# Swin block on one core: softmax sums made by the values' own matmuls, their inverses made by way of DMA, the MLP half a unit later

## The chip, the cores and the metric

One core of a Trainium2 chip runs the whole program in one launch. The metric is the device time of one execution in microseconds (us). The engines are TensorE (PE, with its weight loads shown apart as PEld), VectorE (DVE), ScalarE (ACT), GpSimd (POOL) and SyncE (SP), which here only issues DMAs. Each runs its own instructions in order and waits on semaphores.

## The reference, cut to what matters

```python
B, H, W, C = (32, 56, 56, 128); WS, SS, NH = (7, 3, 16); N = 49; HD = 8; HIDDEN = 512
h = _layernorm(x, norm1_g, norm1_b)
h = jnp.roll(h, shift=(-SS, -SS), axis=(1, 2))          # then cut into 7x7 windows
qkv = hw @ qkv_w + qkv_b
attn = jnp.einsum('bhnd,bhmd->bhnm', q * SCALE, k) + bias[None]   # and the shift mask
attn = jax.nn.softmax(attn, axis=-1)
ow = jnp.einsum('bhnm,bhmd->bhnd', attn, v)
ow = ow @ proj_w + proj_b                               # windows and roll undone
x = shortcut + h
m = jax.nn.gelu(_layernorm(xt, norm2_g, norm2_b) @ fc1_w + fc1_b, approximate=False)
xt = xt + m @ fc2_w + fc2_b
```

## The kernel before

The work is cut into 128 units (`LAST`): a band of 7 rows of two images, 784 tokens in 16 windows. A unit n has four groups g = 0 to 3 of four windows. Everything is float32; a matmul of float32 shows as two instructions in the profile. The order on each engine is written out by hand in one loop over n and g per engine, and semaphores join them.

A group runs in a ring between PE and DVE. PE makes the scores (`scores`, L753 and L759). DVE adds the bias (`biased_scores`, L527); with that, PE may make the next group's rough scores (`scores_for_max`, L721 and L730). DVE takes their maxima (`maxima`, L536), PE turns them (`turn_maxima`, L740), DVE spreads them (`shift_rows`, L544), and PE may begin the next `scores`. ACT makes the exponentials (L440), and PE weighs the values with them one group later (`weigh_values`). That leaves PE three slots in each group that other work fills: after `scores`, after `weigh_values` and after `turn_maxima`. In them PE does the rest of the layer for neighbouring units: transposes of the normalised rows (T1 for attention, T2 for the MLP; `turn`, L688), projections to Q and K (L694), V (`values`, L703), the output projection (`project_heads`, L789), the MLP's first matmul (`fc1`, L796, eight pieces Ma0 to Ma3 of 448 columns and Mb0 to Mb3 of 336) and its second (`fc2`, L806, Fa and Fb).

PE writes these into four PSUM banks: P, which also holds the weighed values and the turned maxima, and G0 to G2. `bank_uses` lists which use takes which bank, in PE's order; `plan` turns that into counts, and `wait_free` makes PE wait until all earlier uses of a bank are drained. ACT drains T1, T2, Q, K, V and M (L408, L413, L421, L431, L445), DVE the projection and F (L576, L586).

`weigh_values` makes two things in bank P for each group: with a stationary matrix of ones the sums of the exponentials, in the columns `SUMS` (L773, eight matmuls of 196 columns), and the weighed values, in `VALUES` (L780, 32 matmuls of 49 columns, two heads adding into the same columns). Sums and values stand on the same partitions, so that DVE's `heads_out` takes the reciprocal of 128x196 sums straight out of PSUM (L550), multiplies (L558) and frees the bank.

Of the kernel before, what the change touches and what calls it, by code (L numbers as in the profile page):

```python
# [33 lines left out]
BANK = 512  # L34


def shape_constants():
# [69 lines left out]
def bank_uses(n, last):  # L107

    if n < 0:
        return [("T1a", "G0"), ("T1b", "G1"), ("Qa", "G2"), ("Qb", "P"), ("Ka", "G0"), ("Kb", "G1"), ("Va", "G2"),  # L110
                ("Vb", "G0"), ("H3", "P")]
    if n == last:
        return [("H0", "P"), ("T2a", "G0"), ("T2b", "G1"), ("Ma0", "G1"), ("Ma1", "G0"), ("Ma2", "G1"), ("Ma3", "G0"),
                ("Pa", "G2"), ("Pb", "P"), ("Mb0", "G1"), ("Mb1", "G0"), ("Mb2", "G1"), ("Mb3", "G0"),
                ("Fa", "G2"), ("Fb", "P")]
    if n > last:
        return [("T2a", "G0"), ("T2b", "G1"), ("Ma0", "G1"), ("Ma1", "G0"), ("Ma2", "G1"), ("Ma3", "G0"),
                ("Mb0", "G1"), ("Mb1", "G0"), ("Mb2", "G1"), ("Mb3", "G0"), ("Fa", "G2"), ("Fb", "P")]
    every = [("T1a", "G0"), ("T1b", "G1"), ("T2a", "P"), ("T2b", "G0"), ("H0", "P"),
# [5 lines left out]
    without = (("T2", "Ma", "Mb", "Fa", "Fb") if n < 2 else ()) + (("Pa", "Pb") if n < 1 else ())  # L125
    if n == last - 1:
        without += ("T1", "Qa", "Qb", "Ka", "Kb", "Va", "Vb")
    return [(x, b) for x, b in every if x[:2] not in without]
# [836 lines left out]
```

## Time and profile before

| | |
|---|---|
| median of 3 runs | 4515.84 us (4515.27 to 4517.26) |
| the profiled execution's own time | 4516.5 us |
| its span, first to last instruction | 4514.7 us |
| mean granted PE clock | 0.996 |
| busy: PE, PEld, DVE, ACT, POOL | 99%, 75%, 82%, 64%, 51% |
| DMA, share of 16 engines | 9.6% over four queues |

The profiled execution lies 0.7 us above the median of the runs, and 1.8 us lie outside its span. Busy shares are means over the whole span; a matmul's end is modelled, so PE's share says only that it hardly ever stood empty.

### The profile page before, as it was taken

What the parts mean: (1) busy time and instruction counts of PE and PEld (TensorE: products, weight loads), DVE (VectorE), ACT (ScalarE), POOL (GpSimd) and SP (SyncE); (2) the same over time, 40 slices, a digit from 0 to 9 for tenths busy, and PEclk for the clock granted to TensorE, in tenths of its full rate; (3) what the DMA queues carried; (4) which work ended last, traced back from release to release, by engine and by line L of the source; (5) the groups of instructions that cost most, each with busy time, mean ns of one, the idle gap of its engine ahead of it and who ended that gap; (6) DMA issues with size and microseconds to landing.
All of it is one profiled execution on the core that took longest, in us unless ns stands there. A gap on an engine that the chain in (4) does not pass through costs nothing.

```text
span 4514.7 us, 220238 instructions
## 1 busy us (share of the span) xinstructions
PE 4448.8 (99%) x100922; PEld 3388.4 (75%) x100922; DVE 3714.5 (82%) x7827; ACT 2897.5 (64%) x3840; POOL 2324.7 (51%) x2311
## 2 busy tenths in 40 slices
PE   5999999999999999999999999999999999999999
PEld 3777777777777777777777777777777777777776
DVE  5888888888888888888888888888888888888885
ACT  3666666666666666666666666666666666666664
POOL 3545554555455445544554555455545554554453
PEclk8999999999999999999999999999999999999999
DMA  1011001100100100011001100110011001001100
GB/s 51 21 28 28 24 25 28 28 25 25 28 27 25 28 27 26 25 28 28 24 25 28 28 24 25 28 28 24 25 28 28 25 27 28 25 24 28 28 21 20
DMA packets 219835, 120.49 MB, mean 27 GB/s; under 512 B 16535, under 2 KB 218519, under 8 KB 218743
## 3 DMA queue, kind: packets, MB, share of 16 engines
q1 hardware_dynamic: 217120, 105.06, 8.3%
q8 instruction: 796, 13.04, 1.2%
q10 hardware_dynamic: 1792, 1.35, 0.1%
q14 instruction: 127, 1.04, 0.1%
HBM read 54.66 MB, written 51.69 MB: 24 GB/s over the span
## 4 chain that ended last, share of the span: by engine, by line
PE 95%; ACT 2%; DVE 1%; DMA 1%; issue 0%; POOL 0%; SPq 0%; DVEq 0%; ACTq 0%; POOLq 0%
PE G L806 19%; PE G L796 14%; PE P L773 9%; PE S L759 9%; PE P L780 8%; PE G L694 6%; PE G L703 6%; PE G L789 4%; PE S L721 4%; PE G L688 4%; PE S L753 3%; PE S L730 3%; PE P L694 2%; PE P L796 2%; ACT h2T L413 2%; PE P L688 1%
## 5 line engine op out<-in xcount | busy, mean ns | idle before, releaser
L350 POOL TENSOR_TENSOR rstd<-vareps,minus_half 112x7 f32<-112x7 f32 x256 | 384.3, 1501 | 2124.6 <-DVE vareps L519 2124.6
L353 POOL TENSOR_SCALAR xn<-X,moments,rstd 112x128 f32<-112x128 f32 x1792 | 1394.9, 793 | 26.7
L536 DVE TENSOR_REDUCE mneg<-S 113x32 bf16<-113x1568 f32 x512 | 917.3, 1792 | 348.3 <-PE S L730 343.0
L440 ACT ACTIVATE probs<-probs 113x1568 f32<-113x1568 f32 x512 | 773.1, 1510 | 649.1 <-DVE probs L527 647.7
L527 DVE TENSOR_TENSOR probs<-S,bias 113x1568 f32<-113x1568 f32 (+1 forms) x640 | 924.4, 1461 | 317.9 <-PE S L759 306.0
L806 PE MATMUL G<-w,gT 128*112 128x128 f32 x7120 | 926.1, 280 | 0.0
L806 PEld LDWEIGHTS G<-w,gT 128*112 128x112 f32 x7120 | 818.3, 177 | 27.4
L550 DVE RECIPROCAL inv<-P 128x196 f32<-128x196 f32 x512 | 702.1, 1371 | 1.1 <-PE P L780 0.9
L796 PE MATMUL G<-h2T,w 128*128 128x448 f32 (+1 forms) x1796 | 677.0, 513 | 2.5 <-ACT h2T L413 2.3
L445 ACT ACTIVATE gT<-G,vec 128x448 f32<-128x448 f32 (+1 forms) x898 | 532.9, 594 | 181.2 <-PE G L796 141.6
L759 PE MATMUL S<-qs,ks 32*113 32x98 f32 x16384 | 516.0, 262 | 0.0
L780 PEld LDWEIGHTS P<-probs,vb 113*32 113x32 f32 x32768 | 452.5, 110 | 45.1
L773 PE MATMUL P<-probs,f_pack 113*32 113x196 f32 x8192 | 460.1, 342 | 7.0
L780 PE MATMUL P<-probs,vb 113*32 113x49 f32 x32768 | 459.2, 207 | 0.0
L796 PEld LDWEIGHTS G<-h2T,w 128*128 128x128 f32 x1796 | 319.6, 189 | 180.9 <-issue 94.4
L759 PEld LDWEIGHTS S<-qs,ks 32*113 32x113 f32 x16384 | 451.3, 175 | 0.0
L408 ACT ACTIVATE hT<-G,vec 128x448 f32<-128x448 f32 (+1 forms) x256 | 165.9, 703 | 440.6 <-PE G L688 440.6
L508 DVE BATCH_NORM_STATS2 stats<-X 112x6 f32<-112x128 f32 x1792 | 369.0, 277 | 16.7 <-DMA X<-in_x 16.6
L421 ACT ACTIVATE qs<-G,part_bias,f_pack 128x392 f32<-128x392 f32 x510 | 305.1, 680 | 11.3 <-PE G L694 5.8
L431 ACT COPY vb<-G 49x512 f32<-49x512 f32 x512 | 296.6, 579 | 6.1
L694 PE MATMUL G<-hT,wqkv 128*128 128x392 f32 x768 | 296.8, 513 | 1.0 <-ACT hT L408 1.0
L773 PEld LDWEIGHTS P<-probs,f_pack 113*32 113x32 f32 x8192 | 212.8, 108 | 104.4 <-ACT h2T L413 26.4
(72 smaller groups left out, 5335.4 us busy)
## 6 DMA issues: line engine op xcount, KB each, us to landing
X<-in_x SPq DMA_DIRECT2D x256, 112.0 KB
out_dram<-X SPq DMA_DIRECT2D x256, 112.0 KB
X<-in_x SPq DMA_DIRECT2D x256, 84.0 KB
out_dram<-X SPq DMA_DIRECT2D x256, 84.0 KB
gT<-k_hot SPq DMA_DIRECT2D x1, 1200.5 KB
w<-in_fc_w ACTq DMA_DIRECT2D x2, 256.0 KB, 7.0
vb<-k_hot SPq DMA_DIRECT2D x1, 384.5 KB
bias_scratch<-probs SPq DMA_DIRECT2D x6, 42.9 KB, 1.8
```

The source lines that it names most:

```text
L353: last = pool.tensor_scalar(dst[:, t, :], src[:, t, :], moments[i][:, t, 0:1], rstd[i][:, t:t + 1], ALU.subtract, ALU.mult)
L440: nc.scalar.activation(tile, tile, ACT.Exp).then_inc(probs_ready, 1)
L445: nc.scalar.activation(gT[:, c, t:t + k], bank[:, 0:k], ACT.Gelu, bias=bias1[:, c:c + 1]).then_inc(free, 1)
L527: last = dve.tensor_tensor(probs[g % 2][USED, :, cols].rearrange("p r (m c) -> p r m c", m=k), S[USED].rearrange("p (r c) -> p r c", r=RG) ...
L536: dve.tensor_reduce(mneg[USED, 8:136].rearrange("p (r x) -> p r x", r=RG)[:, :, 0:8], S[USED].rearrange("p (r c) -> p r c", r=RG)[:, :, 0: ...
L550: dve.reciprocal(inv[:], PV[:, SUMS]).then_inc(inverted, 1)
L694: mm(bank[:, 0:SLOT], wqkv[:, w * C:(w + 1) * C], hT[:, half * SLOT:(half + 1) * SLOT], start=True, stop=True).then_inc(full, 1)
L759: last = mm(S[USED, first:first + PAIR].rearrange("p (h q) -> p h q", h=2), ks[rows, i, 4 * g + w, 0:ROWS_USED], qs[rows, i, 4 * g + w].re ...
L773: mm(PV[32 * r:32 * r + 32, SUMS].rearrange("p (w q) -> p w q", w=4), ones[USED, h, :], tiles[:, r, h], start=(h == 0), stop=(h == 1))
L780: last = mm(PV[32 * r:32 * r + 32, first:first + N], vb[i][USED, 4 * g + w, left:left + 32], tiles[:, r, h, w], start=(h == 0), stop=(h == 1))
L796: mm(bank[:, 0:k], w1[:, c * C:(c + 1) * C], h2T[:, t:t + k], start=True, stop=True).then_inc(full, 1)
L806: last = mm(BANKS[b][0:TOK, i * C:(i + 1) * C], gT[:, c, t:t + TOK], w2[:, c, :], start=(c == 0), stop=(c == 3))
```

## The change

The separate sums matmuls go. The table of values `vb` gets columns of ones beside each head's values (a pitch of 40 columns for two heads), and each head of a pair is written to columns of its own (`4 * N * h`) instead of adding into the same. One matmul thus gives a head's values on its own eight partitions and its sum of exponentials on the eight partitions of the other head of the pair. Bank P then holds 392 columns of weighed values and sums and the 49 turned maxima.

ACT copies the 392 columns out (`heads_out`, now on ACT), two groups into one `raw` tile, and frees the bank. For each such half unit b, SP sends the sums through DRAM to 112 rows of 56 (`sums_to_rows`), DVE takes the reciprocal there (`invert`), SP sends the inverses through DRAM to all 128 partitions (`inverses_to_heads`), POOL masks the second head (`pick`), and DVE puts the heads together and multiplies (`divide`). The order of everything else is written anew: the MLP of a unit begins half a unit later (T2 in group 2 instead of 0, Ma in groups 2 and 3, Mb in group 3, F in groups 0 and 1 of the next unit), V moves from group 3 to 2, and each use gets another bank.

```diff
+PITCH = 40
+CHUNKS = 7
+PIECE = 8 * N // CHUNKS
...
+        every = [("T1a", x), ("T1b", y), ("Fa", z), ("H0", "P"), ("Qa", x), ("Qb", y),
+                 ("Ka", x), ("Kb", y), ("H1", "P"), ("Fb", x),
+                 ("T2a", "P"), ("T2b", y), ("Va", z), ("Vb", y), ("H2", "P"), ("Ma0", z), ("Ma1", x), ("Ma2", y),
+                 ("Ma3", y), ("Pa", z), ("Pb", x), ("H3", "P"), ("Mb0", y), ("Mb1", z), ("Mb2", x), ("Mb3", y)]
...
+            def sums_to_rows(b):
+                sp.wait_ge(heads_copied, 2 * b + 2)
...
+                for p in range(2):
+                    sp.dma_start(sums_scratch.rearrange("c (m p) x -> p m c x", p=2)[p],
+                                 raw[b % 2][pair_rows(p), p, :].rearrange("m (c x) -> m c x", c=CHUNKS)).then_inc(
+                                     sums_out, 16)
+                sp.wait_ge(sums_out, 32 * (b + 1))
+                sp.dma_start(sums[b % 2][:], sums_scratch.rearrange("c m x -> (c m) x")).then_inc(sums_in, 16)
+
+            def inverses_to_heads(b):
+                sp.wait_ge(inverted, b + 1)
...
+                sp.dma_start(inv_scratch.rearrange("c (m d) x -> (c m) d x", d=HD),
+                             inv[b % 2][:].unsqueeze(1).to_broadcast([CHUNKS * NH, HD, PIECE])).then_inc(inv_out, 16)
+                sp.wait_ge(inv_out, 16 * (b + 1))
...
+                sp.dma_start(inv_wide[b % 2][:].rearrange("p (c x) -> p c x", c=CHUNKS),
+                             inv_scratch.rearrange("c p x -> p c x")).then_inc(inv_in, 16)
...
+                pool.tensor_scalar(picked[b % 2][:], raw[b % 2][:, 1, :], pair1, None, ALU.mult).then_inc(pair_picked, 1)
...
+            def heads_out(n, g):
...
+                bank, free = wait_full(act, n, f"H{g}")
+                if n < LAST and (n, g) != (LAST - 1, GROUPS - 1):
+                    act.wait_ge(shift_set, group + 3)
+                nc.scalar.copy(raw[b % 2][:, :, 4 * N * second:4 * N * second + 4 * N],
+                               bank[:, WEIGHED].rearrange("p (h x) -> p h x", h=2)).then_inc(free, 1)
+                act.wait_ge(*drained(n, f"H{g}"))
+                act.sem_inc(heads_copied, 1)
...
-            def heads_out(group):
-                g = group % GROUPS
-                dve.reciprocal(inv[:], PV[:, SUMS]).then_inc(inverted, 1)
...
+            def invert(b):
+
+                dve.wait_ge(sums_in, 16 * (b + 1))
...
+                dve.reciprocal(inv[b % 2][:], sums[b % 2][:]).then_inc(inverted, 1)
+
+            def divide(b):
+
+                dve.wait_ge(pair_picked, b + 1)
...
+                dve.scalar_tensor_tensor(heads[:], raw[b % 2][:, 0, :], pair0, picked[b % 2][:],
+                                         ALU.mult, ALU.add).then_inc(heads_picked, 1)
+                dve.wait_ge(heads_picked, b + 1)
+                dve.wait_ge(inv_in, 16 * (b + 1))
...
-                for h in range(2):
-                    for r in range(RG):
-                        mm(PV[32 * r:32 * r + 32, SUMS].rearrange("p (w q) -> p w q", w=4), ones[USED, h, :],
-                           tiles[:, r, h], start=(h == 0), stop=(h == 1))
                 for w in range(4):
                     for h in range(2):
                         for r in range(RG):
-                            left = 32 * (2 * r + h) - 2 * HD * h
-                            first = VALUES.start + N * w
+                            left, first = PITCH * (2 * r + h) - HD * h, 4 * N * h + N * w
                             last = mm(PV[32 * r:32 * r + 32, first:first + N], vb[i][USED, 4 * g + w, left:left + 32],
-                                      tiles[:, r, h, w], start=(h == 0), stop=(h == 1))
+                                      tiles[:, r, h, w], start=True, stop=True)
```

PE, groups 1 and 2 of a unit before: rough scores of the next group, sums and values, Ma0, maxima turned, Ma1 to Ma3, scores, Mb.

```order
L721 MATMUL S<-bias_max,bf_pack 64x392 x8
L730 MATMUL S<-ks,qs 128x98 x16
L773 MATMUL P<-probs,f_pack 32x196 x8
L780 MATMUL P<-probs,vb 32x49 x32
L796 MATMUL G<-h2T,w 128x448
L740 MATMUL P<-bf_pack,mneg 128x49 x2
L796 MATMUL G<-h2T,w 128x448 x3
L753 MATMUL S<-shift,bf_pack 128x98 x16
L759 MATMUL S<-qs,ks 113x98 x16
L796 MATMUL P<-h2T,w 128x336
L796 MATMUL G<-h2T,w 128x336 x3
```

PE now, from T2 in group 2 to Ma3 in group 3. The lines are those of the changed kernel: L815 T2, L830 V, L848 and L857 rough scores, L902 values, L918 `fc1`, L867 maxima turned, L880 and L886 scores.

```order
L815 MATMUL P<-f_pack,xn 128x112 x4
L815 MATMUL G<-f_pack,xn 128x112 x3
L830 MATMUL G<-wqkv,hT 49x64 x32
L848 MATMUL S<-bias_max,bf_pack 64x392 x8
L857 MATMUL S<-ks,qs 128x98 x16
L902 MATMUL P<-probs,vb 32x49 x32
L918 MATMUL G<-h2T,w 128x448 x2
L867 MATMUL P<-bf_pack,mneg 128x49 x2
L918 MATMUL G<-h2T,w 128x448
L880 MATMUL S<-shift,bf_pack 128x98 x16
L886 MATMUL S<-qs,ks 113x98 x16
L918 MATMUL G<-h2T,w 128x448
```

The sums' row is gone, T2 and V stand directly ahead of the first `fc1`, and the fourth piece of 448 columns (Ma3, the last row) has moved behind the next `scores`; by the table it goes to the same bank y as Ma2.

ACT, groups 1 to 3 of a unit before: exponentials, a table load, eight pieces of the hidden layer, a table load, two exponentials, V out.

```order
L440 ACTIVATE probs<-probs 113x1568
L445 ACT_TABLE_LOAD
L445 ACTIVATE gT<-G,vec 128x448 x4
L445 ACTIVATE gT<-P,vec 128x336
L445 ACTIVATE gT<-G,vec 128x336 x3
L440 ACT_TABLE_LOAD
L440 ACTIVATE probs<-probs 113x1568 x2
L431 COPY vb<-G 49x64x8 x4
```

ACT now, from the T2 drains (L492) in group 2 to the last exponentials of the unit; L510 is V out, L519 exponentials, L524 the hidden layer, L536 the new copy.

```order
L492 ACTIVATE h2T<-P,vec 128x448
L492 ACTIVATE h2T<-G,vec 128x336
L510 COPY vb<-G 49x64x8 x4
L519 ACTIVATE probs<-probs 113x1568
L524 ACT_TABLE_LOAD
L524 ACTIVATE gT<-G,vec 128x448 x2
L536 COPY raw<-P 128x2x196
L524 ACTIVATE gT<-G,vec 128x448 x2
L524 ACTIVATE gT<-G,vec 128x336 x2
L536 COPY raw<-P 128x2x196
L524 ACTIVATE gT<-G,vec 128x336 x2
L519 ACT_TABLE_LOAD
```

T2, V, an exponential, a table load and the first hidden pieces, which were spread over groups 0 to 3, now stand in one run, with the new copy inside the hidden pieces.

SP now, in one unit; the rows of loads and stores (L301, L307) are the only ones that it had before.

```order
L361 DMA sums_scratch<-raw 8x7x56 x2
L365 DMA sums<-sums_scratch 112x56
L371 DMA inv_scratch<-inv 896x1x56
L376 DMA inv_wide<-inv_scratch 128x7x56
L307 DMA out_dram<-X_0 56x4x128 x2
L307 DMA out_dram<-X_0 56x3x128 x2
L361 DMA sums_scratch<-raw 8x7x56 x2
L365 DMA sums<-sums_scratch 112x56
L301 DMA X<-in_x 56x4x128 x2
L301 DMA X<-in_x 56x3x128 x2
L371 DMA inv_scratch<-inv 896x1x56
L376 DMA inv_wide<-inv_scratch 128x7x56
```

Ten DMAs are added to the eight of a unit, in four legs for each half unit, and each leg waits on SP for the one before it.

## Rows read from the trace of the kernel before

**Rows 1.** The page, busy time, share and instructions of each engine.

```profile
PE 4448.8 (99%) x100922; PEld 3388.4 (75%) x100922; DVE 3714.5 (82%) x7827; ACT 2897.5 (64%) x3840; POOL 2324.7 (51%) x2311
```

**Rows 2.** The page, chain that ended last, shares by engine.

```profile
PE 95%; ACT 2%; DVE 1%; DMA 1%; issue 0%; POOL 0%; SPq 0%; DVEq 0%; ACTq 0%; POOLq 0%
```

**Rows 3.** Busy time in the four groups of one unit, summed.

```profile
sum 34.61, PE 34.55 PEld 26.40 DVE 28.90 ACT 22.65 POOL 18.12; mean PE 8.64 PEld 6.60 DVE 7.22 ACT 5.66 POOL 4.53
```

**Rows 4.** Timeline of weight loads around `weigh_values`: start, duration, engine, line.

```profile
2009.62 0.14 PEld L721 LDWEIGHTS S<-bias_max,bf_pack 49*64 49x64 bf16 x8 [0.47 <-DVE probs L527]
...
2010.38 0.50 PEld L773 LDWEIGHTS P<-probs,f_pack 113*32 113x32 f32 x16
...
2010.93 0.92 PEld L780 LDWEIGHTS P<-probs,vb 113*32 113x32 f32 x64
...
2011.91 0.93 PEld L806 LDWEIGHTS G<-w,gT 128*112 128x112 f32 x8
...
2012.77 0.21 PEld L740 LDWEIGHTS P<-bf_pack,mneg 113*128 113x128 bf16 x2
...
2012.91 1.80 PEld L806 LDWEIGHTS G<-w,gT 128*112 128x112 f32 x16
```

**Rows 5.** Timeline of PE's other steps in the same unit.

```profile
2003.62 2.50 PE L796 MATMUL G<-h2T,w 128*128 128x448 f32 x6
...
2014.84 0.21 PEld L753 LDWEIGHTS S<-shift,bf_pack 32*128 32x128 bf16 x16
...
2015.96 1.85 PEld L703 LDWEIGHTS G<-wqkv,hT 128*49 128x49 f32 x64
...
2017.89 0.93 PEld L806 LDWEIGHTS G<-w,gT 128*112 128x112 f32 x8
...
2024.42 0.68 PEld L688 LDWEIGHTS G<-f_pack,xn 112*128 112x128 f32 x7
...
2025.06 0.93 PEld L806 LDWEIGHTS G<-w,gT 128*112 128x112 f32 x8
```

**Rows 6.** Timeline of ACT, and the transposes that its T2 drain waits for.

```profile
2010.29 1.28 ACT L440 ACT_TABLE_LOAD   x1
...
2011.59 1.52 ACT L440 ACTIVATE probs<-probs 113x1568 f32<-113x1568 f32 x1
...
2019.42 2.36 ACT L431 COPY vb<-G 49x512 f32<-49x512 f32 x4
...
2025.92 0.44 PEld L688 LDWEIGHTS P<-f_pack,xn 112*128 112x128 f32 x4
...
2026.62 0.72 ACT L413 ACTIVATE h2T<-P,vec 128x448 f32<-128x448 f32 x1 [0.26 <-PE P L688]
```

**Rows 7.** Groups of instructions by line and shape: busy us, mean ns of one, idle.

```profile
L550 DVE RECIPROCAL inv<-P 128x196 f32<-128x196 f32 x512 | 702.1, 1371 | 1.1 <-PE P L780 0.9
...
L773 PE MATMUL P<-probs,f_pack 113*32 113x196 f32 x8192 | 460.1, 342 | 7.0
...
L445 ACT ACTIVATE gT<-G,vec 128x448 f32<-128x448 f32 x512 | 324.3, 633 | 169.1 <-PE G L796 139.0
...
L431 ACT COPY vb<-G 49x512 f32<-49x512 f32 x512 | 296.6, 579 | 6.1
...
L413 ACT ACTIVATE h2T<-G,vec 128x336 f32<-128x336 f32 x128 | 80.6, 630 | 92.2 <-PE G L688 92.2
...
L614 DVE TENSOR_TENSOR bias<-bias,f_pack 128x392 f32<-128x392 f32 x3 | 1.7, 563 | 0.1
```

**Rows 8.** DMA issues of the whole run: KB each, median us to landing.

```profile
bias_scratch<-probs SPq DMA_DIRECT2D x6, 42.9 KB, 1.8
```

**Rows 9.** Timeline of SP, one unit's four stores.

```profile
2026.94 2.07 SPq L279 DMA_DIRECT2D out_dram<-X  x4
```

**Rows 10.** DMA share, 2026 to 2033 us, 40 slices of 0.175 us, in tenths.

```profile
DMA  0000000000588468995357300000000000000000
```

**Rows 11.** DMA queue of SP, 39.9 to 44 us: packets, MB, share of 16 engines.

```profile
q1 hardware_dynamic: 855, 0.16, 21.5%
```

More of the change, by code:

```diff
@@ L99, in shape_constants @@
     return k
-F32_PARTS = (("perm", TOK), ("ident", TOK), ("spread", 2), ("ones", 64), ("mask", 3 * N), ("parts", 4))
+F32_PARTS = (("perm", TOK), ("ident", TOK), ("spread", 2), ("pairs", 2), ("mask", 3 * N), ("parts", 4))
 BF16_PARTS = (("both", 128), ("turn", 2 * N), ("select", 512))
 VECTORS = 11
[L107 to L119, printed above, removed]
[5 rows of a table removed]
[L125 to L128, printed above, removed]
@@ L375, in _ @@
             add_proj_bias(1)
-            for n in range(LAST + 1):
+            for n in range(LAST + 2):
+                if n >= 2:
+                    if n >= 3:
+                        wait_full(pool, n - 1, "T2b")
+                    normalise(1, n - 2)
+                    add_fc2_bias(n - 2)
+                if 1 <= n <= LAST:
+                    pick(2 * n - 1)
                 if n + 2 < LAST:
@@ L381, in _ @@
                     add_proj_bias(n + 2)
[L382 to L386 removed]
+                if n < LAST:
+                    pick(2 * n)
         @block.scalar
@@ L473, in _ @@
                 exponentials(n, 1)
+                heads_out(n, 1)
                 if back:
-                    for c in range(4):
-                        hidden(n, f"Ma{c}", c, 0)
-                    for c in range(4):
-                        hidden(n, f"Mb{c}", c, 1)
-                exponentials(n, 2)
-                exponentials(n, 3)
+                    norm2_out(n, "T2a", 0)
+                    norm2_out(n, "T2b", 1)
                 if front:
                     if n == 0:
-                        act.wait_ge(v_cleared, 2)
+                        act.wait_ge(v_cleared, 6)
                     v_out(n, "Va", 0)
                     v_out(n, "Vb", 1)
+                exponentials(n, 2)
+                if back:
+                    hidden(n, "Ma0", 0, 0)
+                    hidden(n, "Ma1", 1, 0)
+                heads_out(n, 2)
+                if back:
+                    hidden(n, "Ma2", 2, 0)
+                    hidden(n, "Ma3", 3, 0)
+                    hidden(n, "Mb0", 0, 1)
+                    hidden(n, "Mb1", 1, 1)
+                heads_out(n, 3)
+                if back:
+                    hidden(n, "Mb2", 2, 1)
+                    hidden(n, "Mb3", 3, 1)
+                exponentials(n, 3)
+            heads_out(LAST, 0)
             for n in (LAST, LAST + 1):
@@ L862, in _ @@
                             values(n, "Vb", 1)
+                    if g == 3:
                         if back:
-                            fc2(n, 0, range(3, 4))
+                            fc1(n, "Ma3", 3, 0)
+                        if n >= 1:
+                            project_heads(n)
                     if more:
@@ L911, in _, with whole_fc1, whole_fc2 @@
                         if front:
-                            wait_drained(n, "Vb")
-            fc2(LAST - 1, 1, range(2, 3))
+                            wait_drained(n, "Va", "Vb")
+            def whole_fc1(n):
+                wait_drained(n, "T2a", "T2b")
+                for half in range(2):
+                    for c in range(4):
+                        fc1(n, f"M{'ab'[half]}{c}", c, half)
+            def whole_fc2(n):
+                wait_drained(n - 1, "Ma3", "Mb3")
+                fc2(n, 0, range(0, 4))
+                fc2(n, 1, range(0, 3))
```

301 lines of the change are left out of this document (177 added, 124 removed), and 5 rows, old and new, of the table every.

## The prediction

> **What bounds the kernel now.** I read the page first: PE is busy 99% of the span and no other engine over 82% [rows 1], and the chain that ended last runs on PE for 95% [rows 2]. Then I cut one unit out of the middle and summed its four groups: 34.61 us, of which PE stood empty 0.06; DVE worked 28.90, ACT 22.65, POOL 18.12 [rows 3]. So a unit takes as long as PE's instruction list, and DVE's, ACT's and POOL's work lies beside it. The questions are how much list goes away, and whether another engine then holds PE up in the new order.
>
> **What goes away on PE.** The timeline gives the price on the path: sums' first weight load at 2010.38, values' first load at 2010.93 [rows 4], so 0.55 us a group. The grouped rows say 460.1 us busy for L773 [rows 7], 0.90 a group over 512; that counts matmuls overlapping the values' own loads, and the next work starts only when those loads are through (2011.91, 0.98 after their start). The gain lies between 0.55 and 0.90; I take 0.55, the distance in time: 512 x 0.55 = 282 us, 2.2 a unit. The values' matmuls keep their number and shape, and writing each head to its own columns costs nothing that a row would price. PE's list would be 32.4 us a unit.
>
> **What the new order puts on the path.** The order shows one long run of ACT work from T2 to Ma2, and PE's Ma3 behind it: Ma3 goes to the bank of Ma2, so PE may not begin it before ACT has drained Ma2, and behind Ma3 stand `project_heads` and the rough scores. Both sides, from the first weight load of T2 (time 0):
>
> ACT. T2a's drain begins 0.70 after T2a's first load (2025.92 to 2026.62) and takes 0.72 [rows 6]; T2b 0.63 [rows 7]; V's four copies 2.36, the table load and its gap 1.30 (2010.29 to 2011.59), the exponentials 1.52 [rows 6]; Ma0 and Ma1 2 x 0.63 [rows 7]; the new copy of 128x392; Ma2 0.63. No row has that copy. Below, a COPY of 512 columns took 0.579, by width 0.44 for 392; above, an activation of 448 columns took 0.633 [rows 7]. I take 0.50, near the COPY, being one. Sum: 0.70 + 0.72 + 0.63 + 2.36 + 1.52 + 1.30 + 1.27 + 0.50 + 0.63 = 9.63.
>
> PE, starts to next starts: seven transposes 0.64 (2024.42 to 2025.06), V 1.93 (2015.96 to 2017.89) [rows 5], rough scores 0.76 (2009.62 to 2010.38), values alone 0.98, maxima turned 0.14 (2012.77 to 2012.91) [rows 4], three Ma pieces 3 x 0.83 (2.50 for three), scores 1.12 (2014.84 to 2015.96) [rows 5]. Sum 8.06.
>
> PE is 1.57 early; two hand-overs by semaphore at some 0.04 make 1.64 (0.45 of it already at the second half of V, which shares its bank with T2b: T2b is drained at 2.05, PE wants the bank at 0.64 + 0.97). This happens in the 126 units from n = 2 on: 126 x 1.64 = 207 us lost.
>
> On that path ACT also meets the table load. It starts at 2010.29 and the exponentials at 2011.59, after a load of 1.28 [rows 6]: only 0.02 beside it. The Trainium skill's page "ScalarE: Activation LUTs", section "What ACT_TABLE_LOAD costs", adds a drain of about 1380 ns to each such load of 1283. The trace does not show this drain; by the page the run would be 1.38 longer, which is a rival below.
>
> **What is hidden, and its cover.** DVE loses a reciprocal of 1.371 [rows 7] and two products a group; it gains for each half unit a reciprocal of 112x56 (1.371 x 56/196 = 0.39, with a start of its own at most 0.5), one 128x392 two-input instruction (0.56, as L614 [rows 7]) and two products of 196 columns (under 0.56 together). Below 2 us for two groups, where over 2.7 of reciprocals went: it stays under 28.90. The reciprocal now stands between maxima and shift, on the ring; PE covers it there with two pieces of `fc2` in group 1 and with Mb0 and Mb1 in group 3. Without cover it would cost at most 2 x 0.5 x 128 = 128 us. ACT's other three copies of 0.50 fit into its 11.96 idle. POOL's `pick` costs 0.8 (a plain pass) to 2.5 (as its normalising passes) twice a unit, into 16.5 idle. Moved T1, Q, K, F and projection keep their durations.
>
> **The four DMA legs of a half unit.** Sums legs: two issues at 2.07/4 = 0.52 [rows 9], landing 1.8 from issue [rows 8], one issue more and again about 1.8: 5.0 from copy to sums. Group 1's reciprocal is wanted some 6.5 after its copy (scores 1.12, K and F 2.5, rough scores 0.8, maxima 1.8, then turning); group 3's some 7, since its copy stands late in the ACT run but Ma3's wait delays that group too. 1.5 to spare. Inverse legs: 896 pieces of 224 bytes. The four stores (784 pieces) were issued at 2026.94 and their traffic ended in slice 22, at 2030.0 [rows 9, 10]: 3.1 us for a like number. Small reads went at 0.215 x 16 x 4.1 / 855 = 16.5 ns of an engine each [rows 11], under 1 us for 896 on 16 engines. I take 3.2 a leg, 6.4 for both. From the reciprocal to its `divide` lie one and a half groups or more; after SP's four issues of the X load, the shorter of the two cases leaves 8.6, and `divide` may be another 1.1 late before DVE is late for the next bias: 9.7, or 4.9 a leg. Hidden, unless a leg takes half as long again.
>
> The Trainium skill's page "DMA: Bandwidth & Descriptors", "Specifications", says transfers below 512 B make the engine read, modify and write. No row here has small writes to DRAM: those of 224 bytes would take the write leg from 3.2 to an estimated 4.8 if that doubles its 1.6 of data. Both legs would be 8.0, still under 9.7, so the sum stays, but the lateness rival gets a larger chance.
>
> **Sum.** The profiled execution took 4516.5 (span 4514.7, 1.8 around it; 0.7 above the median of the runs). 4516.5 - 282 + 207 = 4441. The ends of the program I take as even: the last unit's DMA chain has F, T2 and `fc1` of other units beside it.
>
> **Rivals.**
> - A: ACT's run does not hold PE, or much less: the copy at 0.44, T2a's drain beginning earlier, overlaps between ACT's instructions. Against: every piece is a row. Fully: 4516.5 - 282 = 4234; half: 4338.
> - B, slower: the inverses come late to `divide`, which holds DVE and then the bias and PE's next rough scores. It decides beyond 9.7 us for the two legs; at 11 a unit grows 1.3, 4441 + 166 = 4607; from 10.3 on the gain is gone (0.6 x 126 = 76). For it: four legs in a row where before no computation waited for a DMA in the loop. Against: 6.4 from rows.
> - C: gain and loss nearly cancel: the copy at 0.63, and a wait on ACT for its own copy that drains it, 0.2 to 0.6 a unit more: 4466 to 4517.
> - D: each table load drains ACT for 1.38: 4441 + 126 x 1.38 = 4615. Against it, 0.02 in [rows 6].
>
> **Chances.** Forecast, 4390 to 4490: 0.62. A, 4234 to 4390: 0.14, nearly all above 4330. C above 4490: 0.10. B: 0.12. D: 0.02. A measurement of this kernel can tell about 0.2% from no change, 9 us. Faster by more takes the forecast, A and half of C: 0.80; within: 0.05; slower: 0.15. The range 4355 to 4545 leaves out some 0.1 of A and most of B and D, under 0.2 together; the likeliest case alone has 4390 to 4490.
>
> **What would show it.** Right: no sums rows, and the values' load right behind the rough scores; a wait of PE at `fc1` L918 for ACT L524 of about 1.2 in every unit (150 us in all) and at V L830 for ACT L492 of about 0.4; ACT without a gap from T2a to Ma2; a copy row near 500 ns; no DVE wait for `sums` or `inv_wide`; a unit of 34.0. Wrong: DVE waiting at L660 or L677 for a DMA and PE at L848 for DVE (B); PE busy throughout at 32.4 a unit (A); a gap beside ACT_TABLE_LOAD (D). The forecast is wrong as a whole if PE's waits at L918 and L830 come to less than 0.8 or more than 2.2 a unit.

## The result, and the profile after

The changed kernel took 4359.39 us (median of 4 runs, 4358.50 to 4360.76) against 4515.56 for the kernel before (4 runs, 4514.35 to 4517.26): a ratio of 0.9652, 95% interval 0.9640 to 0.9663. It is 156 us faster, where the prediction had 75: the direction and the place of the new wait were right, the size was less than half of what came.

The page of the changed kernel, busy time of each engine, and the chain that ended last:

```profile
PE 4136.3 (95%) x92730; PEld 3129.5 (72%) x92730; DVE 3297.3 (76%) x7315; ACT 3101.7 (71%) x4352; POOL 2673.2 (61%) x2571
...
PE 75%; ACT 20%; issue 2%; DVE 1%; DMA 1%; POOL 0%; SPq 0%; ACTq 0%; DVEq 0%; POOLq 0%
```

PE fell from 99% to 95% [rows 1] and a fifth of the chain now runs on ACT, where it had 2% [rows 2]. The unit that was cut into its four groups before [rows 3], cut again from rough scores to rough scores (time, busy and number of instructions of PE, PEld, DVE, ACT, POOL; granted clock, DMA share, GB/s):

```profile
2008.74:2016.64 7.90, 7.90 (x170) 6.03 (x169) 6.84 (x21) 5.25 (x8) 1.81 (x2) 1.00 0.38 91
2016.64:2024.28 7.64, 7.64 (x163) 5.52 (x162) 5.21 (x7) 6.97 (x11) 7.25 (x9) 1.00 0.10 22
2024.28:2032.92 8.64, 8.62 (x235) 7.55 (x235) 7.30 (x21) 5.09 (x8) 3.14 (x2) 1.00 0.27 54
2032.92:2041.95 9.03, 7.85 (x164) 5.22 (x160) 6.26 (x11) 6.93 (x10) 8.58 (x9) 1.00 0.19 51
sum 33.21, PE 32.01 PEld 24.32 DVE 25.61 ACT 24.24 POOL 20.77; mean PE 8.00 PEld 6.08 DVE 6.40 ACT 6.06 POOL 5.19
```

A unit went from 34.61 to 33.21. Three groups still have PE without a gap; the last of the four, in which Ma3 stands, holds PE empty for 9.03 - 7.85 = 1.18. The timeline of weight loads there, in the middle of the program:

```profile
1996.73 0.39 PEld L815 LDWEIGHTS P<-f_pack,xn 112*128 112x128 f32 x4
...
2000.46 0.78 PEld L902 LDWEIGHTS P<-probs,vb 113*32 113x32 f32 x64
2001.31 0.30 PEld L918 LDWEIGHTS G<-h2T,w 128*128 128x128 f32 x2
...
2006.27 0.30 PEld L918 LDWEIGHTS G<-h2T,w 128*128 128x128 f32 x2 [1.34 <-ACT gT L524]
```

Two things are to be read here; the first line is T2a's first load. Values alone take 2001.31 - 2000.46 = 0.85 from their first load to the next work's; sums and values took 2011.91 - 2010.38 = 1.53 [rows 4]. So a group is 0.68 shorter, not 0.55. And Ma3 (the last line) waits 1.34 for ACT. ACT from the T2 drains to the piece Ma2, whose end releases that load:

```profile
1997.38 0.72 ACT L492 ACTIVATE h2T<-P,vec 128x448 f32<-128x448 f32 x1 [1.74 <-PE P L815]
1998.00 0.62 ACT L492 ACTIVATE h2T<-G,vec 128x336 f32<-128x336 f32 x1
1998.70 2.37 ACT L510 COPY vb<-G 49x512 f32<-49x512 f32 x4
2001.10 1.51 ACT L519 ACTIVATE probs<-probs 113x1568 f32<-113x1568 f32 x1
2002.63 1.28 ACT L524 ACT_TABLE_LOAD   x1
2003.93 1.16 ACT L524 ACTIVATE gT<-G,vec 128x448 f32<-128x448 f32 x2
2004.97 0.49 ACT L536 COPY raw<-P 128x392 f32<-128x392 f32 x1
2005.58 0.64 ACT L524 ACTIVATE gT<-G,vec 128x448 f32<-128x448 f32 x1
```

From 1997.38 to 2006.22 ACT never stands for more than 0.12. With T2a's drain 0.65 behind T2a's first load the run is 9.49 (9.63 was forecast). The waits of PE for ACT over the whole run (us in total, times, longest; PEld for the weight load, PE for the matmul row itself), and the one wait of DVE for the inverses:

```profile
PEld G L918 <- ACT gT L524: 167.3, 125, 1.6
...
PE G L918 <- ACT gT L524: 146.5, 125, 1.5
...
PEld G L830 <- ACT h2T L492: 20.9, 125, 0.2
...
DVE oT L677 <- DMA inv_wide<-inv_scratch: 5.5, 1, 5.5
```

In the loop no product waited for an inverse; the 5.5 are in the last unit. Three of the new instructions by line (busy us, mean ns) and the new DMAs (KB each, median us to landing):

```profile
L536 ACT COPY raw<-P 128x392 f32<-128x392 f32 x512 | 247.7, 484 | 237.4 <-DVE shift L651 234.0
L440 POOL TENSOR_SCALAR picked<-raw,f_pack 128x392 f32<-128x392 f32 x256 | 326.2, 1274 | 28.5 <-ACTq L539 28.5
...
L660 DVE RECIPROCAL inv<-sums 112x56 f32<-112x56 f32 x256 | 126.3, 493 | 0.4 <-DMA sums<-sums_scratch 0.4
```

```profile
inv_scratch<-inv SPq DMA_DIRECT2D x256, 196.0 KB, 3.1
inv_wide<-inv_scratch SPq DMA_DIRECT2D x256, 196.0 KB, 2.6
```

**Where the 157.8 us of span went.** Up to the scores of unit 3 the new kernel gains 2.6. The 124 units from there to the last go from 34.60 to 33.22 in the mean: 124 x 1.375 = 170.4. From the last unit's start to the end it loses 15.2 (69.4 became 84.6). In a unit, 4 x 0.68 = 2.72 go away. Ma3's weight load waits 167.3 in all, but for part of that time matmuls loaded earlier still run: PE itself stands empty there for 146.5. With the 20.9 at V the waits bring back (146.5 + 20.9)/126 = 1.33. 2.72 - 1.33 = 1.39, and 1.375 was measured.

The lost 15 are in the chain at the end, where no later unit covers the DMA legs (start, us, what):

```profile
4315.77 3.11 DMA inv_scratch<-inv
4318.89 2.74 DMA inv_wide<-inv_scratch
```

These two legs are 5.9 of it. The rest was not taken apart: further up PE waits in this stretch for the last exponentials, the MLP that begins half a unit later ends later, and the granted clock of the stretch is 0.94 in the mean against 0.98 before.

### The profile page after: what moved, and what is told of

It is laid out like the page before. It is cut to its first block, busy times and chain, and to the rows that moved or that the text cites. A ratio compares the mean times of both kernels' runs of the same rounds, so it can differ in the third digit from the quotient of the medians.

```text
span 4356.9 us, 208702 instructions
## 1 busy us (share of the span) xinstructions
PE 4136.3 (95%) x92730; PEld 3129.5 (72%) x92730; DVE 3297.3 (76%) x7315; ACT 3101.7 (71%) x4352; POOL 2673.2 (61%) x2571
## 3 DMA queue, kind: packets, MB, share of 16 engines
q14 instruction: 164, 1.34, 0.1%
## 4 chain that ended last, share of the span: by engine, by line
PE 75%; ACT 20%; issue 2%; DVE 1%; DMA 1%; POOL 0%; SPq 0%; ACTq 0%; DVEq 0%; POOLq 0%
PE G L928 19%; PE G L918 10%; PE G L821 9%; PE P L902 7%; PE S L886 7%; ACT vb L510 7%; ACT gT L524 5%; PE G L911 5%; ACT probs L519 4%; PE S L848 4%; PE G L815 3%; PE G L830 3%; PE S L857 3%; PE S L880 3%; ACT L524 2%
## 5 line engine op out<-in xcount | busy, mean ns | idle before, releaser
L421 POOL TENSOR_SCALAR xn<-X,moments,rstd 112x128 f32<-112x128 f32 x1792 | 1414.0, 803 | 26.7
L524 ACT ACTIVATE gT<-G,vec 128x448 f32<-128x448 f32 x1020 | 572.0, 586 | 591.3 <-PE G L918 554.7
L918 PE MATMUL G<-h2T,w 128*128 128x448 f32 x2040 | 811.1, 523 | 148.8 <-ACT gT L524 146.5
L928 PE MATMUL G<-w,gT 128*112 128x128 f32 x7120 | 888.9, 276 | 0.7 <-ACT gT L524 0.7
L519 ACT ACTIVATE probs<-probs 113x1568 f32<-113x1568 f32 x512 | 773.4, 1511 | 10.0 <-DVE probs L634 5.1
L918 PEld LDWEIGHTS G<-h2T,w 128*128 128x128 f32 x2040 | 336.9, 189 | 285.4 <-ACT gT L524 167.3
L886 PE MATMUL S<-qs,ks 32*113 32x98 f32 x16384 | 517.1, 262 | 0.0
L902 PE MATMUL P<-probs,vb 113*32 113x49 f32 x32768 | 473.7, 209 | 4.6 <-ACT probs L519 3.9
L886 PEld LDWEIGHTS S<-qs,ks 32*113 32x113 f32 x16384 | 452.2, 175 | 0.0
L821 PE MATMUL G<-hT,wqkv 128*128 128x392 f32 x1022 | 442.4, 535 | 1.7 <-ACT hT L487 1.2
L902 PEld LDWEIGHTS P<-probs,vb 113*32 113x32 f32 x32768 | 402.9, 110 | 48.8 <-issue 5.1
L536 ACT COPY raw<-P 128x392 f32<-128x392 f32 x512 | 247.7, 484 | 237.4 <-DVE shift L651 234.0
L500 ACT ACTIVATE ks<-G,part_bias,f_pack 128x392 f32<-128x392 f32 x512 | 307.2, 683 | 64.3 <-PE G L821 64.2
L651 DVE TENSOR_TENSOR shift<-P,f_pack 128x98 bf16<-128x98 f32 x512 | 133.0, 260 | 285.6 <-PE P L867 285.6
L440 POOL TENSOR_SCALAR picked<-raw,f_pack 128x392 f32<-128x392 f32 x256 | 326.2, 1274 | 28.5 <-ACTq L539 28.5
L510 ACT COPY vb<-G 49x512 f32<-49x512 f32 x512 | 297.8, 582 | 19.9 <-PE G L830 3.7
```

What stands on the lines that cost most here:

```text
L421: last = pool.tensor_scalar(dst[:, t, :], src[:, t, :], moments[i][:, t, 0:1], rstd[i][:, t:t + 1], ALU.subtract, ALU.mult)
L500: last = nc.scalar.activation(dst, bank[:, 0:SLOT].rearrange("p (w q) -> p w q", q=N), ACT.Identity, bias=part_bias[:, 2 * t + x:2 * t + x ...
L510: last = nc.scalar.copy(vb[(n + 1) % 2][rows, 8 * half:8 * half + 8, :].rearrange("p w (h c) -> p w h c", c=PITCH)[:, :, :, 2 * HD * e:2 * ...
L519: nc.scalar.activation(tile, tile, ACT.Exp).then_inc(probs_ready, 1)
L524: nc.scalar.activation(gT[:, c, t:t + k], bank[:, 0:k], ACT.Gelu, bias=bias1[:, c:c + 1]).then_inc(free, 1)
L821: mm(bank[:, 0:SLOT], wqkv[:, w * C:(w + 1) * C], hT[:, half * SLOT:(half + 1) * SLOT], start=True, stop=True).then_inc(full, 1)
```

## The experiments

The main theory after the result: the sums cost 0.68 a group on PE's list; the new wait is ACT's run less PE's list since T2, by way of the bank that Ma2 and Ma3 share; the DMA legs are hidden.

**e1, the kernel before without its sums matmuls.** The reciprocal takes the values instead, so that DVE has the same work; the output is no softmax.

```diff
-                for h in range(2):
-                    for r in range(RG):
-                        mm(PV[32 * r:32 * r + 32, SUMS].rearrange("p (w q) -> p w q", w=4), ones[USED, h, :],
-                           tiles[:, r, h], start=(h == 0), stop=(h == 1))
-                dve.reciprocal(inv[:], PV[:, SUMS]).then_inc(inverted, 1)
+                dve.reciprocal(inv[:], PV[:, VALUES]).then_inc(inverted, 1)
```

> The kernel before with its sums matmuls left out and nothing else moved; DVE's reciprocal reads the values' columns instead, at the same size, so the output is no softmax. It prices the sums on PE alone. Theory 1 (the forecast's step that failed is the price of the sums: the values' stream itself is shorter when no sums stand ahead of it, 0.85 us instead of 0.98): 0.68 a group goes, 512 x 0.68 = 348, some 4170 us, a little more where the ring with DVE holds. Theory 2 (the sums cost 0.55 as forecast, and the rest of the gain of the change came from elsewhere in the new order): 4516 - 282 = 4234 us or more.

Measured: 4331.26 (4330.08 to 4333.26), ratio 0.9591 (0.9575 to 0.9607): 185 us gained, less than either theory has. One unit of it, from group 0 to group 3 (group 2 left out):

```profile
2014.59:2022.97 8.38, 7.85 (x164) 5.46 (x163) 7.75 (x17) 7.71 (x12) 0.00 (x0) 1.00 0.19 50
2022.97:2031.87 8.90, 8.71 (x155) 5.01 (x154) 7.37 (x20) 6.58 (x9) 5.19 (x6) 1.00 0.17 49
...
2040.68:2047.70 7.02, 6.93 (x174) 6.01 (x173) 6.11 (x8) 4.07 (x7) 4.43 (x5) 1.00 0.02 5
sum 33.11, PE 32.30 PEld 24.20 DVE 28.84 ACT 22.73 POOL 18.07; mean PE 8.07 PEld 6.05 DVE 7.21 ACT 5.68 POOL 4.52
```

A unit is 1.50 shorter, not 2.72. Group 0 has PE empty for 0.53. Its weight loads show why (the wait stands in brackets):

```profile
2017.32 0.14 PEld L740 LDWEIGHTS P<-bf_pack,mneg 113*128 113x128 bf16 x2 [0.43 <-DVE mneg L536]
...
2020.59 0.30 PEld L694 LDWEIGHTS P<-hT,wqkv 128*128 128x128 f32 x2 [0.64 <-DVE oT L558]
...
2025.80 0.11 PEld L740 LDWEIGHTS P<-bf_pack,mneg 113*128 113x128 bf16 x2 [0.91 <-DVE mneg L536]
```

In the old order PE's work between the rough scores and the turned maxima is too short for DVE's maxima (1.79) once the sums are gone, and the second piece of K waits for bank P, which only DVE's two products free (L558). So the missing matmuls alone do not give the whole gain in the old order. That the rest comes from ACT freeing bank P in place of DVE, from the slots being filled anew and from DVE's smaller work (28.84 here, 25.61 in the changed kernel) is argued from these waits; no run tries one of them alone.

**e2, the kernel before with narrow sums:** the eight matmuls stay but write 49 columns instead of 196.

```diff
-                        mm(PV[32 * r:32 * r + 32, SUMS].rearrange("p (w q) -> p w q", w=4), ones[USED, h, :],
-                           tiles[:, r, h], start=(h == 0), stop=(h == 1))
+                        mm(PV[32 * r:32 * r + 32, 0:N], ones[USED, h, :],
+                           tiles[:, r, h, 0], start=(h == 0), stop=(h == 1))
```

> As e1, but the eight sums matmuls stay with all their weight loads, each over 49 columns (one window) instead of 196, so the sums are not those of the softmax. If the sums cost PE by their columns, as the values' matmuls do, eight of 49 columns cost 8/32 of 0.85 = 0.21 a group, and this kernel lies 512 x 0.21 = 109 us above e1. If they cost by their weight loads (0.50 for 16 loads before), it lies 200 us or more above e1, near 4400.

Measured: 4335.24 (4334.28 to 4336.28), ratio 0.9600 (0.9585 to 0.9614), only 4 us above e1. Since e1 is held by DVE in places, the time says little: the narrow matmuls lie in waits that e1 has anyway. The trace does tell the two prices apart:

```profile
2016.39 0.25 PEld L773 LDWEIGHTS P<-probs,f_pack 113*32 113x32 f32 x16 [0.21 <-ACT h2T L413]
2016.55 0.80 PEld L780 LDWEIGHTS P<-probs,vb 113*32 113x32 f32 x64
2017.42 0.30 PEld L688 LDWEIGHTS G<-f_pack,xn 112*128 112x128 f32 x3
```

All 16 loads of the sums are still there, and the values begin 0.16 behind the first and take 0.87 to the next work, where 0.85 is their time alone. That is 0.18 a group, near the 0.21 by columns and far from the 0.50 by loads. The sums cost PE by their columns.

**e3, Ma3 in another bank than Ma2.** In the changed kernel, z is the bank of Ma0, which ACT drains two pieces before Ma2. The uses behind Ma3 are dealt to the three banks anew.

```diff
-                 ("Ma3", y), ("Pa", z), ("Pb", x), ("H3", "P"), ("Mb0", y), ("Mb1", z), ("Mb2", x), ("Mb3", y)]
+                 ("Ma3", z), ("Pa", x), ("Pb", y), ("H3", "P"), ("Mb0", x), ("Mb1", z), ("Mb2", y), ("Mb3", x)]
```

> The changed kernel with another bank table: Ma3 goes to z instead of Ma2's bank y, the projection to x and y, Mb0 to Mb3 to x, z, y, x. Theory 1 (PE's wait of 1.25 us at Ma3 is for the drain of Ma2 at the end of ACT's run, and nothing else is late there): 126 x 1.25 = 158 us less, 4202 us, a unit of 31.96. Theory 2 (ACT or the ring with DVE is close behind, so that the wait moves to the next use): 4260 to 4359 us, with a new wait of PE for ACT at the projection or Mb0, or for DVE at the rough scores.

Measured: 4216.00 (4215.02 to 4216.84), ratio 0.9335 (0.9322 to 0.9349), 143 us below the changed kernel. The sum row of one unit:

```profile
sum 31.96, PE 31.94 PEld 24.30 DVE 25.47 ACT 24.11 POOL 20.69; mean PE 7.99 PEld 6.08 DVE 6.37 ACT 6.03 POOL 5.17
```

PE is empty for 0.02 of 31.96, so this unit is PE's list alone: 34.61 - 31.96 = 2.65 of the 2.72 are realised. The shared bank was the wait, and this kernel beats both. The 143 us are what the row of PE's own wait at Ma3 had (146.5), not what that of its weight load had (167.3). The mean unit is 32.08: DVE now waits 34 times for the sums, 21.5 us in all, where it waited once before.

**e4, the copy of group 2 behind Ma2** in the changed kernel, which takes it out of ACT's run.

```diff
-                heads_out(n, 2)
                 if back:
                     hidden(n, "Ma2", 2, 0)
+                heads_out(n, 2)
```

> The changed kernel with ACT's copy of group 2 (heads_out) moved behind the drain of Ma2 instead of ahead of it. Theory 1 (the length of ACT's run up to Ma2 sets PE's wait): Ma2 is drained 0.53 earlier (0.49 and the wait for its own end), 126 x 0.53 = 67 us less, 4292 us. Theory 2 (PE's wait is set by something else than the place of the copy): no change, 4359. If the sums, which now leave 0.65 later, come late for the reciprocal in group 3: slower than theory 1 by up to 0.65 x 126 = 80 us.

Measured: 4282.37 (4280.03 to 4284.70), ratio 0.9482 (0.9468 to 0.9497), 77 us below the changed kernel; PE's wait at that line fell from 1.34 to 0.73 a unit. The length of ACT's run sets PE's wait.

**e5 and e6, one and two extra write legs.** In the changed kernel, SP writes the inverses once (e5) or twice (e6) more, each time waiting for the landing, before the real write.

```diff
+                for k in range(1):
+                    sp.dma_start(extra_scratch.rearrange("c (m d) x -> (c m) d x", d=HD),
+                                 inv[b % 2][:].unsqueeze(1).to_broadcast([CHUNKS * NH, HD, PIECE])).then_inc(extra_out, 16)
+                    sp.wait_ge(extra_out, 16 * (1 * b + k + 1))
```

> The changed kernel with one more write of the inverses to DRAM in every half unit, waited for on SP ahead of the real write. The real legs land 3.1 and 2.6 us after issue in the changed kernel's trace, 5.7 together; with one more it is 8.8. Theory 1 (the two legs have until about 9.7 us before divide makes DVE late for the next bias): still hidden, 4359 within 9 us. Theory 2 (the legs are already near their limit in the shorter unit of 33.2 us): DVE waits for inv_wide at its multiplications, and a unit grows by up to the whole 3.1 us: 4400 to 4750.

> The same with two more writes: 11.9 us for the legs. Theory 1: 2.2 us beyond 9.7, some 2.2 us a unit for 126 units, less what runs beside PE's wait of 1.3 at fc1: 4470 to 4640, with DVE waiting for inv_wide<-inv_scratch at L677 and PE for DVE at the rough scores. Theory 3 (legs have room for a whole further group, about 8 us more): still 4359.

Measured: e5 4423.54 (4408.74 to 4442.74), ratio 0.9796 (0.9766 to 0.9826), 64 us slower than the changed kernel; e6 5350.43 (5342.43 to 5367.26), ratio 1.1850 (1.1824 to 1.1877), 991 us slower. Theory 3 is out. Theory 1 missed both sizes; e5 lies in the range of theory 2. SP of e5 in a half unit that came out late:

```profile
2006.04 0.62 SPq L374 DMA_DIRECT2D extra_scratch<-inv  x1
2009.20 0.60 SPq L377 DMA_DIRECT2D inv_scratch<-inv  x1
2013.58 0.40 SPq L382 DMA_DIRECT2D inv_wide<-inv_scratch  x1
```

and DVE of e5, the reciprocal and the products of this half unit:

```profile
2005.04 0.49 DVE L666 RECIPROCAL inv<-sums 112x56 f32<-112x56 f32 x1
...
2016.32 0.64 DVE L683 TENSOR_TENSOR oT<-heads,inv_wide 128x196 f32<-128x196 f32 x2 [1.78 <-DMA inv_wide<-inv_scratch]
```

The reciprocal ended at 2005.53 and the product could have begun at 2014.54 (2016.32 less its wait), 9.0 later. Of the 1.78 that DVE stood, 0.95 reached PE at the next rough scores; so PE stays free of it up to 9.0 + 0.83 = 9.8 from the reciprocal's end, or 9.3 from the first leg's issue, where the prediction had 9.7. Legs at the median keep that, and 88 of 124 units of e5 lie within 0.3 of the changed kernel's 33.21. What theory 1 left out is that the legs scatter. The real write took 4.4 here (2009.20 to 2013.58) instead of 3.1; 40 of e5's 256 real writes took over 4.0. So did 34 in the changed kernel (5.1 at most), where the slack takes them.

The time is lost in few units. The 124 units from unit 3 on are 75 us longer in sum than the changed kernel's, of the 84 that lie between the two profiled executions (4442.7 and 4358.7). Nine units of 38.6 to 40.2 make 56 of it, and they are those with the only nine half units in which the extra and the real write both took over 4.0. In one of them (its rows: POOL, DVE, and the busy time of all engines in two stretches):

```profile
1811.43 2.07 POOL L438 TENSOR_TENSOR X<-X,bfc 112x896 f32<-112x896 f32 x1
...
1811.46 2.54 DVE L683 TENSOR_TENSOR oT<-heads,inv_wide 128x196 f32<-128x196 f32 x2 [3.10 <-DMA inv_wide<-inv_scratch]
...
1810.00:1814.40 4.40, 1.78 (x11) 1.20 (x10) 2.94 (x3) 2.39 (x4) 4.32 (x4) 1.00 0.29 54
1814.40:1821.40 7.00, 5.65 (x102) 4.77 (x103) 4.10 (x4) 1.51 (x1) 0.66 (x1) 0.52 0.11 21
```

The products came so late that they met POOL's addition to X, and the two took 2.54 instead of 0.64. In all of e5 nine products began while L438 ran: these took 2.1 to 2.3 each and ended 0.22 behind it, and the other 503 took 0.35 to 0.58; in e6, 131 of 132 that began so ended 0.22 to 0.37 behind it. So PE waited 3.9 to 4.2 in these nine units, and behind that wait the granted clock fell from 2.4 to 1.2 GHz in each (0.52 in the second stretch). No run moves POOL's addition, so that it holds the products is read from the rows and not tried.

In e6 the chain that ended last runs on DMA for 50% and on PE for 19%. From the reciprocal's end to the landing of `inv_wide` passed 12.6 (2017.86 to 2030.48), 2.8 beyond 9.8, and DVE waited for `inv_wide` 244 times in 256 half units, where I had counted one half unit of each unit. The 124 units from unit 3 on:

```profile
174.75:5256.39 5081.64, 4321.44 (x89777) 3281.98 (x89776) 3284.74 (x7054) 3020.66 (x4217) 2598.49 (x2471) 0.92 0.30 64
```

A unit takes 40.98 in the mean, 7.8 more than the changed kernel's 33.22. PE is empty for 6.1 of it (1.2 there), which is 4.9 of the 7.8. The rest is that the same instructions take 34.85 a unit instead of 32.03, at a granted clock of 0.92 in the mean instead of 1.00: 32.03/0.92 = 34.8.

**e7, e3 with the sums put back.** They are the eight matmuls of e1's diff in `weigh_values`, with columns of `mask` for the ones, into columns 0 to 195 of bank P, which the values overwrite.

> The kernel with Ma3 in a bank of its own (4216, PE nearly never waiting) with the eight sums matmuls of 196 columns put back ahead of the values, with a constant in place of the ones, into columns that the values then write over, so the result stays the same. It prices the sums where PE's list is the bound. Theory 1 (0.68 us a group on the path): 4216 + 348 = 4564, down to 4520 where the wait of 0.35 for the maxima in group 3 takes some of it. Theory 2 (0.55, as predicted): 4216 + 282 = 4498, down to 4454. Theory 3 (0.90, the grouped row): 4677.

Measured: 4546.01 (4543.96 to 4548.32), 330 us above e3. The unit grew from 31.96 to 34.73 between the same rough scores (2013.34 to 2048.07), 2.77 or 0.69 a group. In the mean of the 124 units it grew by 2.66 (32.08 to 34.73), since not every unit of e3 takes 31.96, and 124 x 2.66 is the whole 330; at the start of the program the sums do not show (the thirteenth group's rough scores begin at 146.01 in e7 and at 146.33 in e3). One group of it:

```profile
2022.59 0.50 PEld L900 LDWEIGHTS P<-probs,f_pack 113*32 113x32 f32 x16
2023.14 0.93 PEld L906 LDWEIGHTS P<-probs,vb 113*32 113x32 f32 x64
```

The sums' own loads take 0.55 until the values' begin, as before; but the values' loads then take 0.93, and 0.78 without sums ahead. Theory 2 (0.55) is out, and so is 0.90.

**e8, e1 with Ma1 moved ahead of the turned maxima of group 1.**

```diff
                         fc1(n, "Ma0", 0, 0)
+                        fc1(n, "Ma1", 1, 0)
...
-                        for c in range(1, 4):
+                        for c in range(2, 4):
```

> The kernel before without its sums matmuls (4331; it leaves the sums out, so the normalisation is not computed) with the piece Ma1 of fc1 moved from behind the turned maxima of group 1 to ahead of them. In the former PE stood 0.91 us at the turned maxima of group 1, waiting for DVE's maxima with only Ma0 in that slot. Theory 1 (the old order lost part of the gain because the slots between weigh_values and the maxima had become too short for DVE's 1.8 us of maxima): some 0.8 us a unit come back, 126 x 0.8 = 100: 4231. Theory 2 (DVE as a whole, with its reciprocals, paces the old order at 33.2 us a unit): the wait only moves to the rough scores or the second piece of K, 4331 within 15.

Measured: 4304.13 (4303.55 to 4307.89), 27 us below e1. Between the two theories: group 1 fell from 8.90 to 8.53, group 3 rose from 7.02 to 7.19, group 0, where K waits for DVE, stayed at 8.38. The 0.91 was a wait of the weight load, while matmuls of Ma0 still ran: in e1's windows PE was empty for only 8.90 - 8.71 = 0.19 in that group. A wait of PEld is lost time only where PE itself is empty.

**e9, e3 and e4 together.**

> Ma3 in a bank of its own and the copy behind Ma2, both edits together. Each alone came to 4216 and 4282. Theory 1 (the copy cost time only because ACT's run held PE at Ma3, which no longer waits in the kernel of 4216): the late copy is worth nothing any more, 4216 within 9. Rival (the two edits took away different waits): 4216 - 77 = 4139.

Measured: 4248.64 (4245.49 to 4254.34), 33 us above e3. That the late copy brings nothing once Ma3 has its own bank fits theory 1, and the rival is out; that it costs was not expected by either. DVE in group 3:

```profile
2029.52 0.50 DVE L659 RECIPROCAL inv<-sums 112x56 f32<-112x56 f32 x1 [0.77 <-DMA sums<-sums_scratch]
2029.94 0.20 DVE L650 TENSOR_TENSOR shift<-P,f_pack 128x98 bf16<-128x98 f32 x1
```

The sums leave 0.6 later, the reciprocal waits 0.77 for them (74.1 us in 78 waits over the run), `shift_rows` stands behind it, and the scores behind that. SP's first issue was at 2024.53, so the sums' legs took the 5.0 that the prediction gave them; with the wait at Ma3 gone, its 1.5 to spare are gone too. In this kernel the sums are no longer hidden.

**e10, e3 with Mb2 ahead of the turned maxima of group 3.**

```diff
                         fc1(n, "Mb1", 1, 1)
+                        fc1(n, "Mb2", 2, 1)
...
-                            fc1(n, "Mb2", 2, 1)
```

> The kernel of 4216 with Mb2 ahead of the turned maxima of group 3 instead of behind them, where PE stood 0.35 us for DVE's maxima. Theory 1 (the slot was too short): up to 0.35 a unit, 4172. Rival (the slot behind the turned maxima, left with Mb3 alone, is now too short for DVE's spreading of them, 0.26 us and two hand-overs): the wait moves to the scores, 4205 to 4225.

Measured: 4235.32 (4232.44 to 4236.13), 19 us above e3. Theory 1 fell, for the reason that e8 shows: PE was not empty in that 0.35. The rival's place is wrong as well, since the scores do not wait longer:

```profile
2022.15 0.49 ACT L536 COPY raw<-P 128x392 f32<-128x392 f32 x1 [0.45 <-DVE shift L651]
```

It is ACT's copy, which comes behind `shift_rows`, that is now 0.45 late, and with it the exponentials and the T1 and Q drains; PE waits in group 0 of the next unit at the pieces of Q.

**e11, the changed kernel with the sums put back** as in e7.

> The changed kernel, Ma3 in the bank of Ma2, with the eight sums matmuls put back ahead of the values, which write over their columns, so the result stays the same. Theory 1 (PE's wait at Ma3 is ACT's run less PE's list since T2, and one group's sums lie in that list): the list grows by the 2.77 us a unit that the same edit gave the kernel of 4216, the wait falls by 0.69, and 126 x 2.08 = 262: 4621, less up to 20 at the ends. Rival (the wait is a fixed cost of the shared bank): 4359 + 330 = 4690.

Measured: 4617.78 (4616.94 to 4620.48), 258 us above the changed kernel, 3 us from theory 1. Ma3's load:

```profile
2015.99 0.30 PEld L922 LDWEIGHTS G<-h2T,w 128*128 128x128 f32 x2 [0.66 <-ACT gT L524]
```

1.34 became 0.66: the sums of one group, 0.68, lie in PE's list between T2 and Ma3 and come straight off the wait.

## Why the prediction was off

**The step that failed** is the first term of the sum: "The gain lies between 0.55 and 0.90; I take 0.55, the distance in time". That distance counted only the sums' own loads. The values' loads behind them are quicker without them (0.92 before, 0.78 after; 0.93 again in e7), so the term is 0.68 a group. 512 x 0.13 = 67 us of the missing 82 are this. The price of "values alone", 0.98, was off by the same 0.13 (0.85). The matmuls of the kernel before stand further apart than their loads:

```profile
2010.38 0.89 PE L773 MATMUL P<-probs,f_pack 113*32 113x196 f32 x16
2011.10 0.89 PE L780 MATMUL P<-probs,vb 113*32 113x49 f32 x64
```

Start to start they are 0.72, nearer to the 0.68 than the 0.55 between the weight loads.

**The wait of PE behind ACT** held in place and mechanism, and came out smaller: 1.34 at Ma3's weight load (1.2 forecast), 0.17 at the second half of V (0.45 forecast). The run of ACT was 9.49 against 9.63: the drain of T2a begins 0.65, not 0.70, after its first load, and the copy took 484 ns, not 500. PE's list up to Ma3 was 8.20 (1996.73 to 2006.27 less 1.34), with V's 0.17 in it, against 8.06: the transposes of T2 took longer than those of T1 that stood for them, and the values shorter. That ACT's run less PE's list is the right way to price it is shown from three sides: e3 removes the wait, e4 shortens ACT's run, e11 lengthens PE's list, and each moved the time by what the difference says, within 20 us. But the forecast took the whole wait of a weight load for lost time. PE itself stood empty for 146.5 us at Ma3, so that 167 us were lost with V's, where the sum had 207: 40 us more of the gain.

**The ends** were taken as even and lost 12.6, where the sum by groups counted a gain of 4 x 2.72 = 10.9 for the four units there: 23.5 less. 67 + 40 - 23.5 are the missing 82, to within 2. "The last unit's DMA chain has F, T2 and `fc1` of other units beside it" did not hold to the end: the last half unit's inverse legs stand bare in the chain.

**What was hidden stayed hidden** in the changed kernel, as forecast: no DVE wait for a DMA in the loop; DVE's windows fell from 28.90 to 25.61; POOL's `pick` at 1.27 lay in its idle time. The inverse legs were 3.1 and 2.6 where 3.2 each was said. The Trainium skill's page "DMA: Bandwidth & Descriptors", section "Specifications", would by its rule on transfers below 512 B have made the write leg an estimated 4.8, with 1.6 of data that no row shows; the trace has 3.1 for 896 pieces of 224 bytes, near the 3.2 without that rule. No run here writes the same bytes in larger pieces.

**Rivals.** A, that ACT's run does not hold PE, is refuted by the 167.3 us at L918, although the time came near its half-way value of 4338 for another reason. B did not happen, and e5 puts its threshold at 9.3 to 9.8, by where one counts from, where 9.7 was said; but its price, 1.3 us a unit at 11, was too low. The nine half units of e5 whose legs took 11.7 to 12.1 cost 5.4 to 7.0 us each, with POOL's addition and the clock in it. C did not happen. D, a drain at each table load, is refuted: the load begins at 2002.63, 0.02 after the exponentials end, takes 1.28, and the next activation begins at 2003.93, 0.02 later. The Trainium skill's page "ScalarE: Activation LUTs", section "What ACT_TABLE_LOAD costs", puts some 1380 ns of drain beside the load; by that rule ACT's run would have been an estimated 10.87 and PE's wait at Ma3 some 2.7, where 9.49 and 1.34 stand.

The prediction also set the whole saving of PE's list against one new wait, as if the order around it had no share. By e1, 185 of the 348 us can be had in the old order; by e3, 300 in the new one with another bank. The difference of 115 belongs to the new order, the early release of bank P by ACT and DVE's smaller work together, and no run parts them; the changed kernel's 156 is what the shared bank leaves of the 300.

## What to carry to other kernels

Price a removed block of small matmuls by the distance between the starts of its matmuls and its successor's (0.72 here), not of their weight loads (0.55), and treat that as an estimate: the successor may run at another rate without it, as the values did (0.92 and 0.78). A wait of a weight load counts as lost only where the matmul row is empty too. When a table of buffers is rewritten, look for a consumer that must drain one use before the next of the same buffer, and subtract the two engines' lists since they last met; the difference is the wait, and another buffer gives it back. A hidden chain of DMAs has a deadline that can be counted from the trace; leave it room for two slow legs in a row, not for the median one, and look at what the late instruction will then run beside.

## What was not expected of the hardware

- 64 weight loads of 113x32 for the values take 0.92 behind the 16 loads and 196-column matmuls of the sums, 0.80 behind the same loads with 49 columns (e2), and 0.78 without; the same in three kernels (after, e1, e3) against three (before, e7, e11).
- A DRAM write of 196 KB in 896 pieces landed in 3.1 us at the median in every kernel, but 34 of 256 took over 4.0 in the changed kernel, up to 5.1. All 34 are among the 128 that follow the load of X. All overlapped packets of the instruction queue, but so did 191 of the 222 others; the cause stays open.
- A product of DVE that began while POOL's addition of 112x896 ran ended 0.22 to 0.37 behind it (140 of 141 in e5 and e6) and so took up to 2.3; in e5 the others took at most 0.58.
- In e6, where PE is empty for 16% of the span, the granted clock is 0.91 in the mean (stretches at 1.2 GHz among those at 2.4), against 0.993 in the changed kernel, where it is empty for 5%. In the loop of e5 it fell in nine stretches only, each behind a wait of PE of 3.9 to 4.2.
